# A transformer block on eight cores: two up projections moved ahead of the last maxima transpose, and the order of all work units searched anew from there

## The edit

Only the table ORDER differs. No instruction is added or dropped; the order within engines and the ring slots change. The table is permuted nearly everywhere. What stands out:

- At the start TensorE now does both the J1-0 and J0-0 projections before I1 and I0, so that the values' projection P0, P1 has J0-0 and not I1 three places before it in the ring; P1 and the second half's J0-1 come earlier.
- The transpose L0 moves ahead of the second half's last maxima (M7-5, M7-6), and the up projections U0-0 and U0-1 stand between C7 and X7, U0-2 right behind. U0-3 and U0-4 stand among the last steps of attention. Before, only U0-0 came ahead of the last V, and six steps of U came between it and the L1 of the second half.
- Behind the last V, TensorE does U0-5, O7, U0-6, A3, W1, U0-7, D0-0, E0-0, D0-1, E0-1, F0-0, L1, F0-1. Before it did U0-1, O7, U0-2, U0-3, A3, U0-4, W1, U0-5, U0-6, U0-7, D0-0, D0-1, E0-0, E0-1, L1, F0-0, F0-1.
- At the end, E1-0 F1-0 come ahead of E1-1 F1-1.

The two ends of the table, as they stand in the diff:

```diff
 ORDER = """
-e0 f3 s0 e1 s1 w1 n0 f0 i1 n1 B0 q0 f1 B1 s2 q1 w0 s3 i0 J1-0 w2 h1-0 n2 e2 I1 f2 h0-0 J0-0 I0 P0 n3 C0 M0-0 P1 M0-1 M0-2 K0
-B2 q2 B3 M1-0 K1 q3 J1-1 X0 P2 h1-1 C1 P3 S0 M1-1 M1-2 S1 C2 M2-0 V0 S2 K2 M2-1 S3 K3 X1 M2-2 K4 K5 J0-1 h0-1 S4 M3-0 K6 X2
...
-Z0-1 V29 S33 M7-5 S34 Tfly-4 K32 O4 Tfly-5 V30 V31 K33 M7-6 C7 S35 K34 S36 Tfly-6 V32 K35 V33 S37 K36 R0-6 S38 K37 K38 O5 L0
-X7 A2 S39 V34 V35 S40 S41 S42 V36 V37 V38 V39 Tfly-7 U0-0 S43 K39 S44 Tfly-8 K40 V40 V41 S45 S46 O6 S47 Tfly-9 Tfly-10 K41
-K42 V42 Tfly-11 V43 V44 K43 K44 V45 V46 V47 K45 K46 K47 Tw2-0 U0-1 Tw2-1 O7 U0-2 G0-0 U0-3 Tw2-2 A3 G0-1 U0-4 G0-2 R1-0 W1
-R1-1 Tw2-3 R1-2 U0-5 Z1-0 G0-3 R1-3 U0-6 G0-4 R1-4 R1-5 U0-7 D0-0 G0-5 G0-6 D0-1 Z1-1 E0-0 E0-1 G0-7 R1-6 L1 F0-0 Y0-0 F0-1
-U1-0 G1-0 U1-1 U1-2 U1-3 Q0 U1-4 G1-1 G1-2 U1-5 U1-6 G1-3 U1-7 D1-0 G1-4 G1-5 D1-1 Y0-1 E1-0 E1-1 G1-6 Y1-0 G1-7 F1-0 F1-1
-Q1 Y1-1
+f3 s0 s1 n0 e0 n1 e1 e2 w1 B0 q0 f0 B1 q1 w0 i1 f1 s2 J1-0 i0 h1-0 w2 J0-0 h0-0 f2 s3 n2 C0 I1 I0 n3 K0 P0 K1 P1 K2 M0-0
+M0-1 B2 B3 M0-2 C1 q2 C2 q3 J1-1 K3 J0-1 X0 M1-0 S0 M1-1 S1 M1-2 S2 K4 K5 M2-0 h1-1 V0 S3 V1 V2 K6 h0-1 M2-1 K7 M2-2 P2 X1
...
+Tfly-0 O4 L0 V30 K31 K32 Tfly-3 Tfly-2 V31 K33 S34 M7-5 Tfly-1 K34 V32 Tfly-4 V33 S35 M7-6 K35 C7 U0-0 Tfly-5 S36 U0-1 G0-0
+X7 K36 U0-2 O5 S37 Tfly-6 K37 K38 K39 K40 S38 K41 K42 V34 V35 S39 Tfly-7 Tfly-8 S40 S41 V36 K43 Tfly-9 Tfly-10 V37 V38 V39
+S42 Tfly-11 K44 U0-3 A2 S43 S44 V40 K45 V41 V42 S45 K46 S46 K47 G0-1 U0-4 O6 S47 V43 Tw2-0 Tw2-1 G0-2 G0-3 V44 V45 V46 G0-4
+V47 U0-5 Tw2-2 Tw2-3 O7 U0-6 A3 R1-0 G0-5 G0-6 R1-1 W1 R1-2 U0-7 R1-3 Z1-0 D0-0 E0-0 D0-1 E0-1 G0-7 F0-0 R1-4 R1-5 Z1-1 R1-6
+L1 F0-1 Q0 Y0-0 U1-0 Y0-1 U1-1 G1-0 U1-2 G1-1 U1-3 G1-2 U1-4 G1-3 G1-4 U1-5 U1-6 U1-7 Y1-0 D1-0 G1-5 G1-6 G1-7 D1-1 E1-0
+F1-0 Q1 Y1-1 E1-1 F1-1
 """
```

More of the change, by code:

```diff
@@ L56 @@
 ORDER = """
-e0 f3 s0 e1 s1 w1 n0 f0 i1 n1 B0 q0 f1 B1 s2 q1 w0 s3 i0 J1-0 w2 h1-0 n2 e2 I1 f2 h0-0 J0-0 I0 P0 n3 C0 M0-0 P1 M0-1 M0-2 K0
-B2 q2 B3 M1-0 K1 q3 J1-1 X0 P2 h1-1 C1 P3 S0 M1-1 M1-2 S1 C2 M2-0 V0 S2 K2 M2-1 S3 K3 X1 M2-2 K4 K5 J0-1 h0-1 S4 M3-0 K6 X2
-Tw13-0 V1 M3-1 K7 V2 C3 V3 S5 M3-2 S6 K8 S7 O0 K9 S8 K10 V4 K11 V5 S9 S10 M4-0 V6 V7 Tw13-1 M4-1 X3 M4-2 V8 S11 M4-3 Tw13-2
-Tw13-3 V9 M4-4 K12 S12 M4-5 V10 S13 M4-6 C4 S14 K13 O1 V11 S15 Tw13-4 M5-0 M5-1 V12 X4 M5-2 V13 S16 K14 M5-3 O2 S17 V14 M5-4
@@ L61 @@
-K15 S18 M5-5 A0 V15 S19 M5-6 Tw13-5 K16 Two-0 V16 M6-0 V17 S20 M6-1 O3 K17 V18 K18 C5 V19 S21 S22 M6-2 A1 K19 M6-3 X5 W0 K20
-K21 Tw13-6 S23 K22 K23 S24 K24 R0-0 M6-4 V20 K25 M6-5 R0-1 K26 Tw13-7 M6-6 H0 C6 Z0-0 H1 R0-2 M7-0 S25 Tfly-0 V21 V22 Tfly-3
-M7-1 V23 Tfly-2 S26 S27 V24 M7-2 S28 K27 V25 R0-3 X6 M7-3 Tfly-1 S29 V26 R0-4 S30 V27 S31 K28 R0-5 S32 K29 M7-4 V28 K30 K31
-Z0-1 V29 S33 M7-5 S34 Tfly-4 K32 O4 Tfly-5 V30 V31 K33 M7-6 C7 S35 K34 S36 Tfly-6 V32 K35 V33 S37 K36 R0-6 S38 K37 K38 O5 L0
@@ new lines @@
+M0-1 B2 B3 M0-2 C1 q2 C2 q3 J1-1 K3 J0-1 X0 M1-0 S0 M1-1 S1 M1-2 S2 K4 K5 M2-0 h1-1 V0 S3 V1 V2 K6 h0-1 M2-1 K7 M2-2 P2 X1
+P3 S4 S5 M3-0 V3 Tw13-0 X2 M3-1 S6 K8 O0 K9 V4 S7 M3-2 S8 S9 V5 C3 S10 M4-0 Tw13-1 V6 V7 S11 K10 K11 M4-1 M4-2 X3 M4-3 V8
+K12 M4-4 S12 V9 M4-5 S13 M4-6 O1 V10 C4 S14 M5-0 V11 S15 K13 M5-1 K14 K15 Tw13-2 V12 Tw13-3 Tw13-4 O2 X4 M5-2 V13 Tw13-5
+M5-3 S16 V14 V15 M5-4 A0 S17 K16 M5-5 V16 S18 M5-6 V17 Two-0 S19 K17 M6-0 S20 O3 M6-1 S21 K18 K19 K20 M6-2 C5 A1 V18 S22 K21
+M6-3 Tw13-6 K22 Tw13-7 K23 K24 R0-0 W0 X5 Z0-0 M6-4 S23 V19 V20 S24 K25 R0-1 M6-5 S25 K26 V21 R0-2 V22 V23 M6-6 S26 H0 R0-3
@@ new lines @@
+M7-0 R0-4 R0-5 S27 V24 C6 V25 S28 M7-1 H1 K27 M7-2 S29 V26 R0-6 X6 S30 M7-3 V27 Z0-1 K28 V28 S31 S32 V29 S33 K29 K30 M7-4
+Tfly-0 O4 L0 V30 K31 K32 Tfly-3 Tfly-2 V31 K33 S34 M7-5 Tfly-1 K34 V32 Tfly-4 V33 S35 M7-6 K35 C7 U0-0 Tfly-5 S36 U0-1 G0-0
+X7 K36 U0-2 O5 S37 Tfly-6 K37 K38 K39 K40 S38 K41 K42 V34 V35 S39 Tfly-7 Tfly-8 S40 S41 V36 K43 Tfly-9 Tfly-10 V37 V38 V39
+S42 Tfly-11 K44 U0-3 A2 S43 S44 V40 K45 V41 V42 S45 K46 S46 K47 G0-1 U0-4 O6 S47 V43 Tw2-0 Tw2-1 G0-2 G0-3 V44 V45 V46 G0-4
+V47 U0-5 Tw2-2 Tw2-3 O7 U0-6 A3 R1-0 G0-5 G0-6 R1-1 W1 R1-2 U0-7 R1-3 Z1-0 D0-0 E0-0 D0-1 E0-1 G0-7 F0-0 R1-4 R1-5 Z1-1 R1-6
```

## The program it belongs to

```python
def attn(x, Wq, Wk, Wv, Wo, bo):            # causal, 16 heads
    scores = einsum('bhqd,bhkd->bhqk', q, k) / sqrt(16)
    ...
    return softmax(scores) @ v @ Wo.T + bo  # heads joined again
def ffn(x, W1, W2, W3):
    hidden = silu(x @ W1.T) * (x @ W3.T)
    return fwht(hidden) @ W2.T              # Walsh-Hadamard transform
x = x + layernorm(attn(layernorm(x)))
x = x + layernorm(ffn(layernorm(x)))
```

## Baseline

| | before |
|---|---|
| median of 3 runs | 158.14 us (158.13 to 158.35) |
| the profiled execution, its own time | 158.17 us |
| span of its slowest core (core 4) | 156.5 us |
| spans of the eight cores | 153.7, 155.0, 153.6, 154.8, 156.5, 153.7, 154.9, 153.7 us |
| granted TensorE clock of the eight cores | 0.999, 0.979, 0.998, 0.982, 0.973, 0.997, 0.982, 0.999 |
| busy on core 4: PE, DVE, ACT, POOL | 138.6, 111.1, 93.6, 84.3 us |

### Its profile

The page is one execution under the profiler, slowest core; times in us unless marked ns, Lnnn a source line. Parts: engine busy times, 40 slices in busy tenths (PEclk is TensorE's granted clock), DMA queues, the critical chain, the costliest instruction groups (busy, mean ns, idle before and its releaser), DMA issues.

```text
span 156.5 us, 4252 instructions; the slowest of 8 cores (153.6 to 156.5 us)
## 1 busy us (share of the span) xinstructions
PE 138.6 (89%) x1344; PEld 105.3 (67%) x1344; DVE 111.1 (71%) x207; ACT 93.6 (60%) x158; POOL 84.3 (54%) x151
## 2 busy tenths in 40 slices
PE   5749949989988898999999998999999999999960
PEld 1237847769565664555576664667689999999960
DVE  5958896695676769999888879851307896855733
ACT  5992731146555897669683797899956442334400
POOL 6469950010124376840737696879956975033631
PEclk9995997899999999999999999999999999999997
DMA  3760032759900657384000000000000000000022
GB/s 94 196 180 0 17 85 87 214 122 293 283 2 0 201 168 191 60 283 134 2 2 4 0 0 4 0 6 0 4 0 2 6 0 0 4 0 0 1 70 67
DMA packets 8453, 10.89 MB, mean 70 GB/s; under 512 B 880, under 2 KB 6576, under 8 KB 8432
## 3 DMA queue, kind: packets, MB, share of 16 engines
q1 hardware_dynamic: 8432, 10.62, 23.8%
HBM read 5.97 MB, written 0.52 MB: 41 GB/s over the span
## 4 chain that ended last, share of the span: by engine, by line
PE 71%; ACT 9%; issue 8%; DVE 8%; DVEq 1%; POOLq 0%; POOL 0%; ACTq 0%
PE ps L326 31%; PE ps L467 10%; PE ps L449 8%; PE ps L533 7%; PE ps L421 6%; DVE mp L797 5%; ACT Pt L569 3%; PE ps L544 2%; PE ps L436 2%; ACT Ks L562 2%; PE ps L480 2%; PE ps L427 1%; ACT Qs L562 1%; PE ps L509 1%; DVE mp L794 1%
## 5 line engine op out<-in xcount | busy, mean ns | idle before, releaser
L797 DVE TENSOR_REDUCE mp<-ps 128x2 f32<-128x1024 f32 x32 | 38.2, 1221 | 8.3 <-PE ps L427 5.2
L569 ACT ACTIVATE Pt<-ps 128x1024 f32<-128x1024 f32 (+3 forms) x48 | 37.5, 811 | 9.5 <-PE ps L449 8.6
L421 PE MATMUL ps<-Ks,Qs 64*128 64x512 f32 (+1 forms) x96 | 20.7, 435 | 1.6 <-DVE mp L797 0.7
L1001 POOL TENSOR_SCALAR_AFFINE_SELECT Pt<-Pt 128x256 f32<-128x256 f32 x32 | 13.0, 421 | 16.7 <-ACT Pt L569 16.6
L449 PE MATMUL ps<-Qs,Ks 64*128 64x256 f32 (+3 forms) x192 | 19.9, 300 | 2.3 <-DVE mp L797 1.1
L467 PE MATMUL ps<-Pt,Vg 128*32 128x256 f32 (+3 forms) x384 | 21.8, 333 | 0.0
L326 PE MATMUL ps<-wqkv_hi,w_hi 128*128 128x256 f32 x128 | 21.8, 286 | 0.0
L449 PEld LDWEIGHTS ps<-Qs,Ks 64*128 64x128 f32 x192 | 14.4, 185 | 10.0 <-issue 8.9
L920 POOL TENSOR_TENSOR kT<-hid,kT 128x256 fp32r<-128x256 f32 x16 | 12.0, 765 | 13.1 <-ACT kT L562 13.1
L326 PEld LDWEIGHTS ps<-wqkv_hi,w_hi 128*128 128x128 f32 x128 | 18.0, 192 | 0.2
L876 DVE SCALAR_TENSOR_TENSOR hid<-hid,ps 128x256 f32<-128x256 f32 x16 | 6.7, 420 | 12.5 <-ACT hid L632 12.4
(11 more groups left out here) (127 smaller groups left out, 283.6 us busy)
## 6 DMA issues: line engine op xcount, KB each, us to landing
Ks<-kT SPq DMA_DIRECT2D x14, 192.0 KB, 3.2
Qs<-qT SPq DMA_DIRECT2D x14, 96.0 KB, 2.5
stage<-x SPq DMA_DIRECT2D x4, 256.0 KB, 5.5
stage<-w1T SPq DMA_DIRECT2D x1, 1024.0 KB, 7.1
stage<-w3T SPq DMA_DIRECT2D x1, 1024.0 KB, 9.8
stage<-w2T SPq DMA_DIRECT2D x1, 1024.0 KB, 8.6
xq_s<-xq SPq DMA_DIRECT2D x1, 512.0 KB, 7.8
out<-At SPq DMA_DIRECT2D x4, 128.0 KB, 1.7
```

The costliest lines, as they stand in the source:

```text
L421: mm = nc.tensor.matmul(banks[:, half, at:at + w], Qs[rows, 2 * g + pp, i * P:(i + 1) * P], Ks[rows, 2 * g + pp, k0:k0 + w], start=True, s ...
L569: nc.scalar.activation(Pt[:, t % PBUF, :, 0:w].rearrange("p (a f) q -> p f a q", f=2), ring(("S", t))[:, :, 0:2 * w].rearrange("p f (a q) ...
L797: nc.vector.tensor_reduce(mp[:, 2 * pair:2 * pair + 2, slot], banks, AX.X, ALU.max, negate=True).then_inc(m_red, 1)
L1001: nc.gpsimd.affine_select(out=diagonal, in_=diagonal, compare_op=ALU.is_ge, fill=0.0, base=1, pattern=[[0, HG], [2, P // 2]], channel_mult ...
```

## Forecast, written ahead of the run

TensorE was taken as the limit from the last maxima on, with VectorE's maxima sharing it up to 96 us. Gains of 2.0, 0.6 and 0.4 us (3.0) less 1.5 us lost gave net 1.5 us won: 156.7 us, range 154.8 to 158.8.

## Timing with the edit

The kernel now needs 1.3% more time.

| | before | changed |
|---|---|---|
| median | 158.16 us (158.13 to 158.35) | 162.03 us (159.86 to 163.33), 4 runs |
| ratio, undisturbed runs alone (159.86 and 160.76 us) | | 1.0133, 95% interval 1.0083 to 1.0183 |
| the profiled execution, its own time | 158.17 us | 163.31 us |
| span of its slowest core | 156.5 us | 161.8 us |

The account below looks back on a forecast made before the run.

Parts of the forecast that it names:

- The step of the clock: At the start, behind the 2.4 us wait: filling the idle time shrinks the slowest core's 5 us at clock 0.66, 0.6 us won.
- The step of the ring slot: At the start: with J0-0 ahead of I1, TensorE's 2.4 us wait for VectorE's reading of I1 goes, 2.0 us won.
- The step of the last maxima: In the stage of the last maxima: moved up projections fill TensorE's idle 0.78 of 10 us, 0.4 us won.
- The late steps: In the second half's residual: less TensorE work covers VectorE's chain and the copy before W1, 1.0 plus 0.5 us lost.
- The other side that the prediction named: VectorE-limited middle swallows the start's gain, clock falls as before, new waits cost 1.5 us or more: 159.2 us; slower given 0.24.

## Review

### Why the prediction was wrong

Forecast were 156.7 us and a faster kernel; measured was a slower one, 1.3% (0.8% to 1.8%) over before, by the runs of 159.86 and 160.76 us.

**The main cause is TensorE's clock.** The new order of the first units leaves TensorE idle for 0.85 us and again for 0.56 us between 34.8 and 37.4 us, while it waits for the first unit's maxima row and its first exponential; before, the two values' projections P2 and P3 filled 33.6 to 36.6 us there without a gap, and the change moved them behind the second unit's row. Right behind the idle pieces, at 38 us (40 us on one core), six of the eight cores of the profiled execution fell to 1.2 GHz (granted 0.50) for 7 to 10 us, and ended at 157.8 to 161.8 us; the two that kept 2.4 GHz ended at 154.8 and 154.9 us. Those cores end 3.0 to 7.0 us later (the one at 7.0 us also had 0.66 in 25 to 30 us), and the slowest core is the time. Eleven products that compute nothing, put into these two idle pieces, removed the fall on all eight cores of a profiled run: they then ended at 155.2 to 155.4 us, in 156.94 us. Over nine runs the ratio to before became 1.0016 (0.9949 to 1.0083); a tenth, of 168.73 us, had a whole die late. With 28 such products (fillers) at four idle places of the start, three of six runs took 156.9 to 157.8 us, a ratio of 0.9951 (0.9894 to 1.0008), and the other three, with one core to a whole die late, 162.95 to 169.42 us. With the start of before and all the rest changed, no core fell at this place, and the ratio was 1.0057 (1.0000 to 1.0115), with a fourth run of 165.26 us beside the three it takes. The Trainium skill, page "TensorE: Matmul & The Clock Gate", section "What's actually happening", says that a low clock is the default and recent activity releases it, and that the window in which the activity is judged runs on freely and does not start over with the kernel. With the first the trace agrees: 4.98 busy of 5 us with the fillers and no fall, 3.76 without and a fall on six cores. The second would fit that cores with one program and the same idle pieces differ (with this start and the old rest, two cores busy 3.78 and 3.76 of the same 5 us kept their clock there), though no run here shows the phase of that window.

**The step of the clock: if the idle time before the drop is filled, the drop shrinks, 0.6 us won.** This is the step that failed. It treated the clock as a thing of one place, the 5 us at 0.66 behind the 2.4 us wait, and asked only which idle time the change takes away. It never laid the new order out past P1, where the first maxima row, the first scores and the first exponential now follow each other with only pieces of the next unit's maxima between. In place of 0.6 us won, the slowest cores of the runs of 159.86 and 160.76 us ended at 158.3 and 159.2 us, against 154.9 and 154.8 us for the fastest core of the same run: 3.4 and 4.4 us lost. (These two runs left no trace; the mean clocks of their late cores, 0.961 to 0.978, are as in the profiled one.) In before, the core with low stretches at 10 to 15 and at 25 to 30 us ended at 156.5 us, three with a low stretch between 10 and 20 us alone at 154.8 to 155.0 us, and those with none at 153.6 and 153.7 us. The low stretch at 25 to 30 us did not vanish for good either: one core of the changed kernel had it (0.66).

**The step of the ring slot: the first values' projection P0 no longer waits 2.4 us for VectorE to read I1 out of its slot, and 2.0 us of that reach the end.** The wait was real, but only on the four cores that had lost their clock at 10 to 15 us. It was read from the slowest core, which stands in badly for the others at the start. On the four cores with a full clock the wait for VectorE's reading of I1 did not exist; and on a core of the changed kernel with a full early clock the first maxima were reduced at 27.2 us in place of 26.1 us: the queries' projection, now ahead of I1, waits 0.7 us for GpSimd to split its weights, and P0 and P1 both stand ahead of the first maxima. On a core with a low early clock the first maxima came 1.4 us earlier (27.1 for 28.5 us), and the last ones 0.8 us earlier (99.7 for 100.5 us): the maxima on VectorE swallowed the rest. The step was worth 0.8 us on such a core and nothing on one with a full clock.

**The step of the last maxima: 0.4 us won.** Right in kind: TensorE's busy time there rose from 9.22 to 9.93 of 10 us. Yet on cores with a full clock the last maxima are reduced at 99.5 to 99.7 us (changed kernel with 28 fillers), and were at 99.2 us: no gain reached them.

**The late steps: 1.0 us of new waiting at L1, the transpose of the normed rows, and 0.5 us at W1, the output projection.** The sum was near, 1.5 us forecast and 1.9 us measured, but by luck, as the places were others: 0.2 us at L1, 0.7 us at W1, and two waits that the sum did not have, 0.7 us at A3 (the transpose ahead of W1) and 0.3 us at the first up projection of the second half. The chain of the residual took the 7.5 us estimated (122.94 to 130.44 us), but it began 0.45 us before the work that covers it, while W1 still ran, and L1 could start 0.2 us before its end; that work took 6.6 us. At W1 the way over the copies was longer than put.

**The net price of the order** is small beside the clock. Cores whose only low stretch lay between 10 and 20 us ended at 154.8 and 154.9 us, and at 154.8 to 155.0 us in before. Cores with no low stretch before 150 us exist for the changed order only with fillers: 154.8 to 155.2 us with 28 of them and 155.2 to 155.4 us with 11, against 153.6 and 153.7 us in before, so 1.1 to 1.8 us.

**How the parts combine**, on cores with no low stretch before 150 us, and with the 28 fillers where the start is new: 153.6 and 153.7 us for before, 154.8 to 155.2 us for both parts changed, 154.0 us with only the start changed (one core), 155.7 to 156.1 us with only the rest changed. On such a core neither part alone is faster. The rest cost 0.8 us or more with the new start and 2.0 us or more with the old one. For the whole chip the new start can still win: with it and the old rest, and no fillers, one run of four took 156.04 us with every core at 154.2 to 154.5 us, where before mostly takes 158.2 us; the other three took 159.79 to 164.15 us.

**What the late up projections are for.** With the fourth and fifth up projection taken out of the last steps and put behind the last value product (28 fillers in both kernels), a core with full clock ended at 156.0 us in place of 154.8 to 155.2 us: the two waits of 0.7 us went, and 1.8 us of waiting for GpSimd's causal bounds came, behind which six cores lost their clock again. So in that stage up projections cover GpSimd, and the cover missing at A3 and W1 can't be taken back from there for nothing.

**The other side that the prediction named**, the middle swallowing the gain and the clock falling as before, at 159.2 us, came near the measured time, but by "as before" it too missed that the fall would be a new and longer one.

What stays open: the mixture of new start and old rest lost the clock at 50 us behind another idle piece (0.73 us), and the mixture of old start and new rest on one core at 55 us; these were seen and not undone one by one. Why one core falls behind the same idle pieces and another does not is not shown either, nor what made single cores, or a whole die, late in the runs of 162.95 to 169.42 us with fillers and in the one of 165.26 us without.

### What to carry to other kernels

When a dense TensorE program is reordered, lay the new order out through the stretches where TensorE is already broken up by short waits, and count its idle pieces there, not only those that the change removes: a core that loses half its clock for 7 us costs more here (3 us and up) than every wait that the change moved. Read the clock and the waits of all cores, since the slowest one may show a wait that exists only because of its own low clock. A few products that compute nothing, in the idle pieces right ahead of a fall, are a cheap way to test whether the clock is the cause. Give such a kernel several runs: whether a core falls changes from run to run.

### What the runs showed of the hardware

- The clock fell from 2.4 to 1.2 GHz with no long pause before it: the longest idle piece in 34 to 38 us was 0.85 us, and TensorE was busy for 3.76 of the 5 us from 35 us on (core 4). Nearly the same busy time, 3.92 of 5 us, went without a fall on the two cores that kept their clock, which had both been at 0.66 in 10 to 15 us. With the same start and the old rest behind it, two cores with a full clock from the beginning, busy for 3.78 and 3.76 us of these 5, did not fall there either, while five others did: what the engine does in this stretch does not settle it alone.
- Nearly the same idle share without a fall: 3.75 and 4.00 of 5 us in 20 to 30 us, on a core that kept its clock to the end of that stretch, in the changed kernel and in the one with 11 fillers alike.
- Eleven products of 256 columns, 1.55 us in all (0.94 and 0.61 us), took the fall away: with them the cores of the profiled execution ended at 155.2 to 155.4 us, without them six of eight at 157.8 us or later.
- A pause of 1.8 us in the dense late stage (busy 3.10 of 5 us) was followed by a fall too: six of eight cores were at 0.66 to 0.69 in the next 5 us, and two, with 3.21 and 3.38, kept their clock.
